# The causal mask of a state-space scan: from a TensorE product on the segment sums to a VectorE product on the scores

## The chip, the cores and the metric

The kernel runs on one NeuronCore of a Trainium2 chip. The metric is the device time of one execution in microseconds, given as the median of three runs. One more execution was recorded by the hardware profiler; all rows below are from that one, and their times count from the first instruction of its span.

## What is computed

The program is one hybrid block on 4 sequences of 1024 tokens with 128 features: a Mamba-2 layer, a mixture-of-experts layer, an attention layer and the mixture-of-experts layer again, each with its own layer norm and residual. The change touches the scan of the Mamba layer alone:

```python
def _ssd_scan(dt, A, x, Bm, Cm):
    dA = jnp.exp(dt * A[None, None, :])
    dtx = dt[..., None] * x
    def step(h, inp):
        dA_t, dtx_t, B_t, C_t = inp
        h = h * dA_t[:, :, None, None] + dtx_t[..., None] * B_t[:, None, None, :]
        y = jnp.einsum('bhpn,bn->bhp', h, C_t)
        return (h, y)
    ...
```

with 4 heads of width 64 and a state of 128. In chunked form the output of a token within its chunk of 128 tokens is a sum over the earlier tokens j of the same chunk, weighted by (B_j . C_i) times exp of the sum of dt*A over the tokens after j up to i. The first factor is a 128x128 matrix G that the heads share; the second is a 128x128 matrix for each head, the decay. Pairs in which j is later than i must count nothing: that is the causal mask.

## The kernel before

The scan (`mamba_scan`, from L299) works on units: chunk n of sequence b is unit q = 4n + b, 32 units in all. Five engines run their own queues in order and wait for one another through counting semaphores; the order of the work is written by hand as a `step` function for each engine, which says which unit each stage works on (a stage with d = 1 is one unit ahead, with d = -1 one behind). What one step holds:

- **TensorE (PE)**: `front` of the next unit (three transposes and G = B C^T, L420 and L421, into one of two PSUM banks `pT`: 384 columns of transposes and the last 128 columns G), `in_proj` (L409, one of the four 128-row slices of the convolution's input, for all four sequences, seven items ahead), `back` of the unit before (L440, L441, L444: the output within the chunk, the output from the state, the new state), `decays` of the next unit, and `outputs` (L458, L463) of units three and four back.
- **`decays` on PE** (L424 to L430): L428 makes the segment sums of all four heads, `pD = gt^T x ma`, 128x512 in fp32, which the trace shows as two passes. L429 adds the mask to the same PSUM bank: the identity times `far`, a bf16 tile that holds -FAR wherever j is later than i. `pD` is a single bank, so the next unit's L428 waits until ScalarE has read it (`decay_ready`).
- **ScalarE (ACT)**: `decays` (L515: the exponential of pD into `decay`), evacuations (`yT` L520, `all_big` L538, `xB` L509, `pre` L492), the first convolution tap (L494), squares (L529), and once in a chunk, at the end of the step with b = 1, four SiLUs of the next chunk (L502) with a load of the activation table before them and another before the next exponential.
- **VectorE (DVE)**: three convolution taps (L577), `scores` (L587: `M = decay * G`, G repeated for the four heads, read from PSUM), `from_state` (L596), `output` (L615) and `next_state` (L606, four small instructions).
- **GpSimd (POOL)**: `segments` (L645, `ma`), the gate (L654, L658) and `scaled` (L670, `xf`).

The places that matter for the steps below: PE waits in `decays` for `decay_ready` of the unit before, in `in_proj` for the third tap of the item two before it (`conv_tap`; L577 with `acc` as its output, named `m_acc` in the trace), and in `back` for `m_ready`, `xscaled`, `y2_ready` and `h_ready`. DVE's order in one step is

```python
for stage, d in ((tap(1), item), (scores, 0), (tap(2), item), (from_state, -BACK), (tap(3), item),
                 (output, -BACK), (next_state, -BACK)):
```

and `scores` waits for G (`front_psum`), for ACT's evacuation of the other part of G's bank (`xB_ready`), for the decay (`decay_ready`) and for PE's last use of `M` (`y_psum`).

Of the kernel before, what the change touches and what calls it, by code (L numbers as in the profile page):

```python
# [9 lines left out]
BF16 = mybir.dt.bfloat16  # L10
I32 = mybir.dt.int32
U32 = mybir.dt.uint32
ALU = mybir.AluOpType
# [4 lines left out]
P = 128  # L18
# [7 lines left out]
D_INNER, D_STATE, HEADDIM, SSM_HEADS, TAPS = 256, 128, 64, 4, 4  # L26
# [27 lines left out]
def alloc(nc, ctx, prefix):  # L54
    def sb(name, shape, dt=F32):
        return ctx.enter_context(nc.sbuf_tensor(f"{prefix}_{name}", shape, dt))

    def ps(name, shape, dt=F32):
        return ctx.enter_context(nc.psum_tensor(f"{prefix}_{name}", shape, dt))

    def sem(name):
        return ctx.enter_context(nc.semaphore(f"{prefix}_{name}"))

    return sb, ps, sem
# [7 lines left out]
def less(j, n):  # L72

    return max(j - n, 0) if isinstance(j, int) else j - n
# [224 lines left out]
def mamba_scan(nc, sh, args):  # L299
    X, hT, zs = sh.X, sh.hT, sh.zs  # L300
    with ExitStack() as ctx:  # L301
        sb, ps, sem = alloc(nc, ctx, "m2")
# [4 lines left out]
        ma = sb("ma", [P, 2, SSM_HEADS, P])  # L307
        decay = sb("decay", [P, 2, SSM_HEADS, P])
        xB = sb("xB", [P, NB, D_INNER + D_STATE])
        far = sb("far", [P, P], BF16)  # L310
        M = sb("M", [P, 2, SSM_HEADS, P])
        xf = sb("xf", [P, 2, XS_FORMS, SSM_HEADS, HEADDIM])
        xdt, xw, xD = xf[:, :, 0], xf[:, :, 1], xf[:, :, 2]
# [13 lines left out]
        pT = [ps(f"pT{i}", [P, 512]) for i in range(2)]  # L327
        pD = ps("pD", [P, SSM_HEADS, P])
# [2 lines left out]
        pO = ps("pO", [P, 512])  # L331

        wn_ready = sem("wn_ready")
        far_ready = sem("far_ready")
        xbc_psum = sem("xbc_psum")
        pre_ready = sem("pre_ready")
        conv_tap = sem("conv_tap")
# [5 lines left out]
        decay_psum = sem("decay_psum")  # L343
# [24 lines left out]
        BACK, GATED, TURNED, PROJECTED = 1, 2, 3, 4  # L368
# [7 lines left out]
        def index(unit):  # L376
            return unit[0] * NB + unit[1]
# [24 lines left out]
        @block.tensor  # L402
        def _(pe):
            def in_proj(item):

                n, m, _ = item
                pe.wait_ge(conv_tap, less(index(item), 1) * HIST)
                rhs = hT4[:, :, ds(n, 1), :].rearrange("p b c t -> p b (c t)")
                nc.tensor.matmul(pX[m % 2][:], sh.W_inT[:, W_CONV + m * P:W_CONV + (m + 1) * P], rhs,  # L409
                                 start=True, stop=True).then_inc(xbc_psum, 1)  # L410

            def front(unit):
                n, b, s = unit
                q, k = index(unit), b % 2
                if b == 0:
                    pe.wait_ge(xs_ready, (n + 1) * CONV_CHUNKS)
                pe.wait_ge(xB_ready, less(q, 1))
                pe.wait_ge(m_ready, less(q, 1))
                for m in range(3):
                    nc.tensor.transpose(pT[k][:, m * P:(m + 1) * P], xs[s][:, m, b, :], sh.ident[:])  # L420
                nc.tensor.matmul(pT[k][:, 3 * P:4 * P], xs[s][:, 2, b, :], xs[s][:, 3, b, :],  # L421
                                 start=True, stop=True).then_inc(front_psum, 1)

            def decays(unit):  # L424
                q, k = index(unit), unit[1] % 2
                pe.wait_ge(ma_ready, q + 1)
                pe.wait_ge(decay_ready, q)
                nc.tensor.matmul(pD[:], sh.gt[:], ma[:, k, :, :], start=True, stop=False)  # L428
                nc.tensor.matmul(pD[:], sh.ident_bf[:], far[:].unsqueeze(1).broadcast_to([P, SSM_HEADS, P]), start=False,  # L429
                                 stop=True).then_inc(decay_psum, 1)  # L430

            def back(unit):
                n, b, s = unit
                q, k = index(unit), b % 2
                pe.wait_ge(m_ready, q + 1)
                pe.wait_ge(xscaled, q + 1)
                pe.wait_ge(y2_ready, q)
                pe.wait_ge(h_ready, q + 1)
                for h in range(SSM_HEADS):
                    nc.tensor.matmul(pY[:, 0, h, :], M[:, k, h, :], xdt[:, k, h, :], start=True, stop=True)  # L440
                nc.tensor.matmul(pY[:, 1, :, :], xs[s][:, 3, b, :], H[:, b, :, :], start=True,  # L441
                                 stop=True).then_inc(y_psum, 1)
                pe.wait_ge(h_ready, q + NB)
                nc.tensor.matmul(pS[:, 0:D_INNER], xB[:, b, D_INNER:], xw[:, k, :, :], start=True,  # L444
                                 stop=True).then_inc(state_psum, 1)

            def outputs(unit):

                turn, project = exists(at(unit, -TURNED)), exists(at(unit, -PROJECTED))
                q = index(at(unit, -TURNED))  # L450
                k = at(unit, -TURNED)[1] % 2
                pe.wait_ge(yT_ready, q)
                if project:
                    pe.wait_ge(proj_ready, less(q, 1))
                if turn:
                    pe.wait_ge(y4_ready, q + 1)
                    for m in range(2):
                        t = nc.tensor.transpose(pO[:, m * P:(m + 1) * P],  # L458
                                                y4[:, k, 2 * m:2 * m + 2, :].rearrange("p h e -> p (h e)"),
                                                sh.ident[:])  # L460
                if project:
                    for m in range(2):
                        t = nc.tensor.matmul(pO[:, 2 * P:3 * P], yT[:, 1 - k, m * P:(m + 1) * P], Wn[:, m, :],  # L463
                                             start=(m == 0), stop=(m == 1))
                t.then_inc(out_psum, 1)

            def step(unit):
                for stage, d in ((front, FRONT_AHEAD), (in_proj, ITEMS_AHEAD), (back, -BACK), (decays, DECAY_AHEAD)):
                    if exists(at(unit, d)):
                        stage(at(unit, d))  # L470
                if exists(at(unit, -TURNED)) or exists(at(unit, -PROJECTED)):
                    outputs(unit)

            for j in range(ITEMS_AHEAD):
                in_proj((j // NB, j % NB, j // NB % 2))
            pe.wait_ge(far_ready, 1)
            decays((0, 0, 0))
            front((0, 0, 0))
            pe.wait_ge(wn_ready, 2)
            steps(pe, step)  # L480
# [80 lines left out]
        def _(dve):  # L561
            def tap(k):
                def stage(item):

                    j, m, odd = index(item), item[1], item[2]
                    first = HIST - k + odd * P
                    src = pre[:, m, :, first:first + P]
                    if k == 1:
                        dve.wait_ge(pre_ready, j + 1)
                        dve.wait_ge(first_tap, j + 1)  # L570
                    else:
                        dve.wait_ge(conv_tap, j * HIST + k - 1)
                    out = pX[m % 2][:]
                    if k == HIST:
                        dve.wait_ge(xs_ready, less(j, CONV_CHUNKS - 1))
                        out = acc[:, m, :, :]
                    nc.vector.scalar_tensor_tensor(out, src, sh.conv_w[:, m, TAPS - 1 - k:TAPS - k], pX[m % 2][:], ALU.mult,  # L577
                                                   ALU.add).then_inc(conv_tap, 1)
                return stage

            def scores(unit):
                q, k = index(unit), unit[1] % 2
                dve.wait_ge(front_psum, q + 1)
                dve.wait_ge(xB_ready, q + 1)
                dve.wait_ge(decay_ready, q + 1)
                dve.wait_ge(y_psum, less(q, 1))
                nc.vector.tensor_tensor(M[:, k, :, :], decay[:, k, :, :],  # L587
                                        pT[k][:, 3 * P:4 * P].unsqueeze(1).broadcast_to([P, SSM_HEADS, P]),
                                        ALU.mult).then_inc(m_ready, 1)
# [27 lines left out]
            def step(unit):  # L617
                item = ITEMS_AHEAD - 1

                for stage, d in ((tap(1), item), (scores, 0), (tap(2), item), (from_state, -BACK), (tap(3), item),  # L620
                                 (output, -BACK), (next_state, -BACK)):
                    if exists(at(unit, d)):
                        stage(at(unit, d))

            nc.vector.memset(pre[:, :, :, 0:HIST], 0.0).then_inc(hist_clear, 1)
            nc.vector.tensor_scalar(far[:], sh.gt[:], -FAR, None, ALU.mult).then_inc(far_ready, 1)
            nc.vector.memset(H[:], 0.0).then_inc(h_ready, NB)
            for m in range(2):
                nc.vector.tensor_scalar(Wn[:, m, :], sh.W_outT[:, m, :], sh.norm_w[:, m:m + 1], None,
# [69 lines left out]
FAR = 1e30  # L699
# [1622 lines left out]
```

## Time and profile before

| | us |
|---|---|
| median of three runs | 1391.19 (1390.96 to 1392.72) |
| the profiled execution, its own time | 1390.23 |
| its span, first to last instruction | 1388.5 |
| the scan within the span | from 53.9 to 238.9, 185 us |
| PE busy over the span | 1141.0 (82%) |
| DVE busy over the span | 974.1 (70%) |
| ACT busy over the span | 858.9 (62%) |
| POOL busy over the span | 587.3 (42%) |

The profile's page gives averages over four very different layers, so the scan has to be read from windows of its own. In a row of the timeline stand the start, the duration, the engine, the line, the operation, what it writes and reads, and in square brackets how long the engine idled before it and who ended the wait. A matmul's start-to-start distance is what it costs the queue of PE; its duration in the row is longer, since the end of one overlaps the start of the next.

### The profile page before, as it was taken

Reading aid. Unit: us, or ns where it says so; the run is one execution under the profiler, and the core shown is the slowest. Engines: PE = TensorE matmul, PEld = TensorE weight load, DVE = VectorE, ACT = ScalarE, POOL = GpSimd, SP = SyncE. Lnnn points to the kernel's source line nnn. Section 1 sums busy time; section 2 is a strip of 40 time slices with the busy share of each in tenths; the row PEclk is TensorE's granted clock in tenths of the full one; section 3 lists DMA queues with packets and bytes.
Section 4 is the critical chain, followed back from the end, with each engine's and each line's share of the span. In section 5 each row is a group of like instructions: output and inputs, shape, how many; then the busy total and the mean of one; then the engine's idle time right before and its main releaser. Section 6 shows DMA issues by size and latency. Waiting matters only on the chain. (4 is left out here: it accounts for less than half of the span.)

```text
span 1388.5 us, 34386 instructions
## 1 busy us (share of the span) xinstructions
PE 1141.0 (82%) x9744; PEld 797.5 (57%) x9745; DVE 974.1 (70%) x2270; ACT 858.9 (62%) x2031; POOL 587.3 (42%) x662
## 2 busy tenths in 40 slices
PE   4599997677999994546998998979998686999991
PEld 3257775557999992322333333433333656999991
DVE  4477784785666666859896997969971375666666
ACT  4579885525666663431786886868887524666660
POOL 0057786225777771102221222212222225777771
PEclk9789999587999996665998998989999787999996
DMA  4000000250111113851112111211200160111116
GB/s 115 0 1 1 0 1 1 89 201 30 51 52 51 49 50 111 241 190 25 26 37 41 26 28 36 39 27 28 48 5 2 53 237 24 51 51 51 49 53 191
DMA packets 80996, 81.95 MB, mean 59 GB/s; under 512 B 15890, under 2 KB 65682, under 8 KB 80886
## 3 DMA queue, kind: packets, MB, share of 16 engines
q1 hardware_dynamic: 64790, 55.35, 14.3%
q0 software_dynamic: 10240, 21.52, 5.3%
q10 hardware_dynamic: 5856, 3.67, 0.9%
q8 instruction: 62, 1.02, 0.3%
q14 instruction: 48, 0.39, 0.1%
HBM read 51.20 MB, written 29.23 MB: 58 GB/s over the span
## 5 line engine op out<-in xcount | busy, mean ns | idle before, releaser
L2101 DVE TENSOR_REDUCE ag_cand<-ag_pM 128x8 f32<-128x1024 f32 (+2 forms) x288 | 339.2, 1221 | 49.4 <-PE ag_pM L1928 24.3
L2057 ACT ACTIVATE ag_Pt<-ag_pS 128x512 f32<-128x512 f32 x576 | 309.6, 600 | 92.7 <-PE ag_pS L1946 86.7
L1946 PE MATMUL ag_pS<-a_q,a_k 51*128 51x512 bf16 (+3 forms) x768 | 189.4, 339 | 9.7 <-issue 8.6
L1920 PE MATMUL ag_pM<-a_k,a_q 48*128 48x128 bf16 (+3 forms) x1152 | 175.2, 292 | 22.5 <-PEq L1479 10.6
L1986 PE MATMUL ag_pO<-ag_Pt,a_vg 128*32 128x256 f32 (+2 forms) x2304 | 184.6, 398 | 6.8 <-issue 6.4
L1875 POOL TENSOR_SCALAR_AFFINE_SELECT ag_Pt<-ag_Pt 128x512 f32<-128x512 f32 (+1 forms) x96 | 75.6, 789 | 240.8 <-ACT ag_Pt L2057 239.6
L708 POOL DMA_INDIRECT f_xg<-h_rows,f_source x152 | 147.8, 972 | 58.9 <-issue 43.6
L1946 PEld LDWEIGHTS ag_pS<-a_q,a_k 51*128 51x128 bf16 x768 | 56.7, 95 | 139.0 <-ACT ag_Pt L2057 111.6
L1986 PEld LDWEIGHTS ag_pO<-ag_Pt,a_vg 128*32 128x32 f32 x2304 | 49.2, 109 | 76.0 <-issue 51.7
L1920 PEld LDWEIGHTS ag_pM<-a_k,a_q 48*128 48x128 bf16 x1152 | 65.4, 98 | 45.9 <-DVE ag_cand L2101 29.1
L1374 DVE SCALAR_TENSOR_TENSOR f2e_act_r<-f2e_pA,f2e_w,f2e_gl 128x128 f32<-128x128 f32 x228 | 66.0, 345 | 35.3 <-ACT f2e_gl L1328 35.2
L1240 POOL DMA_INDIRECT results<-f2e_yb,f_row x76 | 76.0, 1000 | 30.6 <-issue 21.7
L1240 POOL DMA_INDIRECT results<-f1e_yb,f_row x76 | 75.5, 993 | 31.2 <-issue 21.9
L1374 DVE SCALAR_TENSOR_TENSOR f1e_act_r<-f1e_pA,f1e_w,f1e_gl 128x128 f32<-128x128 f32 x228 | 66.0, 345 | 32.0 <-ACT f1e_gl L1328 31.0
L645 POOL TENSOR_TENSOR m_ma<-all_le,m_a 128x512 f32<-128x512 f32 x32 | 33.4, 1046 | 85.5 <-SPq L301 53.1
L1289 PE MATMUL f2e_pY<-f_We,f2e_act_r 128*128 x456 | 65.2, 279 | 4.2 <-DVE f2e_yb L1383 2.6
L1289 PE MATMUL f1e_pY<-f_We,f1e_act_r 128*128 x456 | 65.2, 279 | 4.1 <-DVE f1e_yb L1383 2.5
L1328 ACT ACTIVATE f2e_gl<-f2e_pG,f2e_w 128x128 f32<-128x128 f32 x228 | 66.7, 362 | 1.6 <-PE f2e_pG L1262 1.5
L1328 ACT ACTIVATE f1e_gl<-f1e_pG,f1e_w 128x128 f32<-128x128 f32 x228 | 66.7, 362 | 1.6 <-PE f1e_pG L1262 1.5
L1262 PE MATMUL f1e_pG<-f1e_xT,f1e_w 128*128 128x128 f32 x456 | 64.3, 278 | 0.0
L1262 PE MATMUL f2e_pG<-f2e_xT,f2e_w 128*128 128x128 f32 x456 | 64.1, 277 | 0.0
L1262 PE MATMUL f1e_pA<-f1e_xT,f1e_w 128*128 128x128 f32 x456 | 64.0, 277 | 0.0
(348 smaller groups left out, 2584.5 us busy)
## 6 DMA issues: line engine op xcount, KB each, us to landing
f_W<-in_We SPq DMA_DIRECT2D x8, 1152.0 KB, 10.3
qk_parts<-aq_part SPq DMA_DIRECT2D x14, 384.0 KB, 3.2
a_q<-qk_parts SPq DMA_DIRECT2D x28, 192.0 KB, 3.6
a_k<-qk_parts SPq DMA_DIRECT2D x28, 192.0 KB, 4.2
f_We<-in_We SPq DMA_DIRECT2D x8, 576.0 KB, 11.4
all_big<-results SPq DMA_DIRECT2D x16, 256.0 KB, 3.2
f2e_back<-results SPq DMA_DIRECT2D x16, 256.0 KB, 5.5
qk_parts<-aq_part SPq DMA_DIRECT2D x14, 256.0 KB, 3.4
```

Of the source, the lines that this page charges most:

```text
L708: nc.gpsimd.indirect_dma_start(sh.xg[j % UNROLL][:], None, sh.h_dram, bass.IndirectOffsetOnAxis(ap=sh.source[:, j:j + 1], axis=0)).then_in ...
L1240: nc.gpsimd.indirect_dma_start(sh.results, bass.IndirectOffsetOnAxis(ap=sh.row[:, j:j + 1], axis=0), yb[j % 2][:], None).then_inc(y_out[j ...
L1262: t = nc.tensor.matmul(p[:, k, :], w1[u][:, m * P:(m + 1) * P], xT[s][:], start=True, stop=True)
L1289: t = nc.tensor.matmul(pY[:, 0:D], act_r[s][:, k, :], sh.We2[:, ds(e, 1), k, :].rearrange("p a d -> p (a d)"), start=(k == 0), stop=(k == ...
L1328: t = nc.scalar.activation(gl[s][:, k, :], pG[s][:, k, :], ACT.Gelu, bias=w[:, BE1 + k:BE1 + k + 1])
L1374: t = nc.vector.scalar_tensor_tensor(act_r[s][:, k, :], pA[s][:, k, :], w[:, BE1 + KR + k:BE1 + KR + k + 1], gl[s][:, k, :], ALU.add, ALU. ...
L1875: nc.gpsimd.affine_select(diag, diag, pattern, ALU.is_ge, zero, base=0, channel_multiplier=-1).then_inc(masked, 1)
L1920: t = nc.tensor.matmul(pM[p][:, r, at * P:(at + count) * P], q[s][rows, j, qt * P:(qt + 1) * P], k[s][rows, j, first * P:(first + count) * ...
L1946: return nc.tensor.matmul(out[:, at * P:at * P + n], k[s][lanes, j, kt * P:(kt + 1) * P], q[s][lanes, j, tiles.start * P:tiles.stop * P], ...
L1986: t = nc.tensor.matmul(pO[32 * h:32 * h + 32, cols[0] * P:cols[1] * P], vg[s][:, key, h, :], src[:, at * P:at * P + n], start=first, stop= ...
L2057: nc.scalar.activation(Pt[u % UNIT_SLOTS][:, r, :], pS[slot][:], ACT.Exp, scale=SCALE).then_inc(s_taken, 1)
L2101: nc.vector.tensor_reduce(out, src, AX, ALU.max).then_inc(m_taken, 1)
```

## The change

TensorE no longer adds the mask to the segment sums (L429 and the tile `far` go), so the exponential gives 1 instead of 0 for pairs with j later than i. VectorE multiplies G by the 0/1 matrix `le` in place, in the last 128 columns of its PSUM bank, before `scores` reads it. The new stage `causal` stands right before `scores` in DVE's step and takes over the waits for G and for the evacuation; `scores` waits for it through the new semaphore `g_ready`.

```diff
-        far = sb("far", [P, P], BF16)
...
-        far_ready = sem("far_ready")
+        g_ready = sem("g_ready")
...
-                nc.tensor.matmul(pD[:], sh.gt[:], ma[:, k, :, :], start=True, stop=False)
-                nc.tensor.matmul(pD[:], sh.ident_bf[:], far[:].unsqueeze(1).broadcast_to([P, SSM_HEADS, P]), start=False,
-                                 stop=True).then_inc(decay_psum, 1)
+                nc.tensor.matmul(pD[:], sh.gt[:], ma[:, k, :, :], start=True, stop=True).then_inc(decay_psum, 1)
...
-            pe.wait_ge(far_ready, 1)
...
-            def scores(unit):
+            def causal(unit):
                 q, k = index(unit), unit[1] % 2
                 dve.wait_ge(front_psum, q + 1)
                 dve.wait_ge(xB_ready, q + 1)
+                G = pT[k][:, 3 * P:4 * P]
+                nc.vector.tensor_tensor(G, G, sh.le[:], ALU.mult).then_inc(g_ready, 1)
+
+            def scores(unit):
+                q, k = index(unit), unit[1] % 2
+                dve.wait_ge(g_ready, q + 1)
                 dve.wait_ge(decay_ready, q + 1)
                 dve.wait_ge(y_psum, less(q, 1))
...
-                for stage, d in ((tap(1), item), (scores, 0), (tap(2), item), (from_state, -BACK), (tap(3), item),
+                for stage, d in ((tap(1), item), (causal, 0), (scores, 0), (tap(2), item), (from_state, -BACK), (tap(3), item),
                                  (output, -BACK), (next_state, -BACK)):
...
-            nc.vector.tensor_scalar(far[:], sh.gt[:], -FAR, None, ALU.mult).then_inc(far_ready, 1)
```

DVE's queue in one step of the scan before; `m_pT` is the bank with G, `m_acc` the output of the third tap:

```order
L577 SCALAR_TENSOR_TENSOR m_pX<-m_pre,m_conv_w,m_pX 128x512 [waits m2_first_tap,m2_pre_ready]
L587 TENSOR_TENSOR m_M<-m_decay,m_pT 128x512 [waits m2_decay_ready,m2_y_psum,m2_xB_ready,m2_front_psum]
L577 SCALAR_TENSOR_TENSOR m_pX<-m_pre,m_conv_w,m_pX 128x512 [waits m2_conv_tap]
L596 TENSOR_TENSOR m_y<-m_pY,m_exp_cum 128x256 [waits m2_y2_ready,m2_y_psum]
L577 SCALAR_TENSOR_TENSOR m_acc<-m_pre,m_conv_w,m_pX 128x512 [waits m2_xs_ready,m2_conv_tap]
L615 TENSOR_TENSOR m_y<-m_y,m_pY 128x256 [waits m2_y3_ready,m2_y1_ready]
L606 SCALAR_TENSOR_TENSOR m_H<-m_H,m_exp_last,m_pS 128x64 [waits m2_state_psum,m2_h_ready,m2_y_psum]
```

The same step of the changed kernel (its lines are numbered a little differently):

```order
L573 SCALAR_TENSOR_TENSOR m_pX<-m_pre,m_conv_w,m_pX 128x512 [waits m2_first_tap,m2_pre_ready]
L582 TENSOR_TENSOR m_pT<-m_pT,all_le 128x128 [waits m2_xB_ready,m2_front_psum]
L589 TENSOR_TENSOR m_M<-m_decay,m_pT 128x512 [waits m2_y_psum,m2_decay_ready,m2_g_ready]
L573 SCALAR_TENSOR_TENSOR m_pX<-m_pre,m_conv_w,m_pX 128x512 [waits m2_conv_tap]
L598 TENSOR_TENSOR m_y<-m_pY,m_exp_cum 128x256 [waits m2_y2_ready,m2_y_psum]
L573 SCALAR_TENSOR_TENSOR m_acc<-m_pre,m_conv_w,m_pX 128x512 [waits m2_xs_ready,m2_conv_tap]
```

One instruction of 128 columns has come in between the first tap and the scores; it does not wait for the decay, and the scores behind it wait for it.

## Rows read from the trace of the kernel before

**Rows 1.** Windows: busy us (instructions) of PE, PEld, DVE, ACT, POOL; TensorE clock; DMA.

```profile
54.00:74.00 20.00, 12.09 (x14) 3.72 (x15) 14.66 (x22) 11.51 (x19) 2.23 (x2) 0.59 0.00 0
...
155.00:176.00 21.00, 20.92 (x121) 15.41 (x120) 17.26 (x42) 18.42 (x43) 16.32 (x17) 1.00 0.00 0
...
212.00:224.00 12.00, 11.57 (x76) 9.39 (x75) 7.05 (x22) 6.59 (x23) 11.22 (x13) 1.00 0.01 2
```

**Rows 2.** Timeline of PE over one round of four units.

```profile
153.25 1.10 PE L428 MATMUL m_pD<-m_ma,all_gt 128*128 128x512 f32 x2 [0.15 <-ACT m_decay L515]
...
155.69 1.12 PE L409 MATMUL m_pX<-m_hT,m_W_inT 128*128 x2
...
158.41 1.02 PE L428 MATMUL m_pD<-m_ma,all_gt 128*128 128x512 f32 x2
...
163.32 1.02 PE L428 MATMUL m_pD<-m_ma,all_gt 128*128 128x512 f32 x2
164.18 0.38 PE L429 MATMUL m_pD<-m_far,all_ident_bf 128*128 128x512 bf16 x1
164.40 0.38 PE L458 MATMUL m_pO<-all_ident,m_y 128*128 128x128 f32 x2
...
165.61 1.02 PE L409 MATMUL m_pX<-m_hT,m_W_inT 128*128 x2
...
173.38 1.10 PE L428 MATMUL m_pD<-m_ma,all_gt 128*128 128x512 f32 x2
```

**Rows 3.** Timeline of ACT in the same round.

```profile
164.60 0.60 ACT L515 ACTIVATE m_decay<-m_pD 128x512 f32<-128x512 f32 x1 [1.38 <-PE m_pD L429]
...
166.21 1.28 ACT L502 ACT_TABLE_LOAD   x1
...
172.64 0.60 ACT L515 ACTIVATE m_decay<-m_pD 128x512 f32<-128x512 f32 x1
```

**Rows 4.** Timeline of DVE in the same round.

```profile
153.31 0.69 DVE L587 TENSOR_TENSOR m_M<-m_decay,m_pT 128x512 f32<-128x512 f32 x1 [1.24 <-ACT m_decay L515]
...
154.90 0.74 DVE L577 SCALAR_TENSOR_TENSOR m_acc<-m_pre,m_conv_w,m_pX 128x512 f32<-128x512 f32 x1
...
163.19 0.42 DVE L596 TENSOR_TENSOR m_y<-m_pY,m_exp_cum 128x256 f32<-128x256 f32 x1 [0.53 <-PE m_pY L441]
...
168.11 0.42 DVE L596 TENSOR_TENSOR m_y<-m_pY,m_exp_cum 128x256 f32<-128x256 f32 x1 [0.82 <-PE m_pY L441]
...
171.44 0.76 DVE L577 SCALAR_TENSOR_TENSOR m_pX<-m_pre,m_conv_w,m_pX 128x512 f32<-128x512 f32 x1 [1.15 <-ACT m_pX L494]
```

**Rows 5.** Groups of instructions by line and shape, 54 to 240 us.

```profile
L587 DVE TENSOR_TENSOR m_M<-m_decay,m_pT 128x512 f32<-128x512 f32 x32 | 21.8, 682 | 14.3 <-ACT m_decay L515 12.8 <-ACT m_xB L509 1.5
...
L596 DVE TENSOR_TENSOR m_y<-m_pY,m_exp_cum 128x256 f32<-128x256 f32 x32 | 13.5, 421 | 14.6 <-PE m_pY L441 14.5
...
L429 PE MATMUL m_pD<-m_far,all_ident_bf 128*128 128x512 bf16 x32 | 12.4, 387 | 0.0
...
L626 DVE TENSOR_SCALAR m_far<-all_gt 128x128 bf16<-128x128 f32 x1 | 0.2, 208 | 0.0
```

**Rows 6.** Timeline, start of the scan: DVE, PE and its weight loads.

```profile
74.52 1.92 PE L428 MATMUL m_pD<-m_ma,all_gt 128*128 128x512 f32 x2
...
78.58 0.69 DVE L587 TENSOR_TENSOR m_M<-m_decay,m_pT 128x512 f32<-128x512 f32 x1 [1.51 <-ACT m_xB L509]
...
80.77 0.30 PEld L409 LDWEIGHTS m_pX<-m_hT,m_W_inT 128*128 128x128 f32 x2 [0.30 <-DVE m_acc L577]
```

**Rows 7.** Timeline, first and last wait of a round, then the scan's end.

```profile
92.55 1.10 PE L428 MATMUL m_pD<-m_ma,all_gt 128*128 128x512 f32 x2 [0.24 <-ACT m_decay L515]
...
211.60 1.09 PE L428 MATMUL m_pD<-m_ma,all_gt 128*128 128x512 f32 x2
...
225.75 0.60 ACT L515 ACTIVATE m_decay<-m_pD 128x512 f32<-128x512 f32 x1 [2.07 <-PE m_pD L429]
...
227.36 0.73 POOL L658 TENSOR_TENSOR m_y<-m_y,m_zs 128x256 f32<-128x256 f32 x1 [1.21 <-ACT m_sq L529]
```

## The prediction

> **What bounds the kernel now.** The change touches the scan alone, so I read windows of the scan first, then one round of it engine by engine, then its two ends. [...] Four units make a round of one chunk, from one L428 that waits for ACT's exponential to the next: 153.25 to 173.38, 20.13 us [rows 2]. Within it the reader should see three stretches with three bounds:
>
> - From 153.25 to 155.69 **DVE leads**. Both M and L428 start on the same event, the end of ACT's exponential; behind M come the second tap, L596 and the third tap, which ends at 154.90 + 0.74 = 155.64 [rows 4], and PE's L409, which waits for it, starts at 155.69. In an undisturbed unit L409 comes 2.29 us after L428 (163.32 to 165.61), here 2.44 [rows 2]; with 0.08 for L428's longer first pass (1.10 against 1.02) the wait is only 0.07 us.
> - From 155.69 to the end of the second L429 after it, 164.18 + 0.38 = 164.56, **PE leads**: unit after unit with no wait, 4.91 us each (158.41 to 163.32) [rows 2]. ACT idles 1.38 us for it and begins at 164.60 [rows 3].
> - From 164.60 **ACT leads**: this exponential, the evacuations, the table load at 166.21, four SiLUs, evacuations, another table load, and the next exponential, which ends at 172.64 + 0.60 = 173.24 [rows 3]; PE's next L428 follows at 173.38. Those 8.64 us hold no wait for PE. PE alone would have come after two units, at 163.32 + 2 x 4.91 = 173.14, so it stands 0.24 us.
>
> **What goes.** L429 costs PE's queue 164.40 - 164.18 = 0.22 us, not the 387 ns of its row, which overlap what follows [rows 2, 5]. There are 32 of them; 32 x 0.22 would be 7.0 us. By the three stretches, of the four in a round:
>
> - the one behind 153.25 gains nothing: L409 still waits for DVE's third tap, and PE's wait there grows from 0.07 to 0.29;
> - the one behind 158.41 gains 0.22: it lies in PE's stretch;
> - the one behind 163.32 gains 0.22: ACT's wait now ends with L428, whose row ends 1.02 after its start, instead of 0.86 + 0.38 = 1.24;
> - the one behind 168.23, the next unit, gains nothing: ACT leads there, and PE's wait before the next L428 grows from 0.24 to 0.45 us.
>
> That is 0.43 us (0.44 before rounding) for a round. From the first such wait, 92.55, to the last, 211.60, there are six rounds [rows 7]: **6 x 0.43 = 2.6 us**.
>
> **What comes in.** The product G x le is 128 columns wide, one operand in PSUM, the result in PSUM. No such row exists. The nearest are the products with one PSUM operand: 682 ns for 512 columns and 421 for 256 [rows 5], so 261 ns for 256 more, and 421 - 130 = **290 ns** for 128. Bounds: 208 ns, the one row of 128 columns, without PSUM, and 421, the row of twice the width [rows 5]. M then needs its result, so it cannot start within the product's last 0.08 us, as DVE's neighbours do; I add 0.03 and take 0.32 us a unit. Where does it lie?
>
> - In the unit of each round whose M waits for ACT, DVE idles 1.24 us between the first tap and M [rows 4]. The product waits for G and its evacuation, which are long done, not for the exponential, so it runs in that idle time. M starts when it did, and the DVE stretch keeps its 2.44 us: this is why the product costs nothing where DVE leads.
> - In the other three units it is 0.32 us each on DVE, which idles 0.53, 0.82 and 1.15 us behind them [rows 4], 2.50 in all against 0.96. Nobody waits for M there: PE uses it a unit later. Those idles shrink and cover it. Without them the round would grow by what they lack.
>
> At the start there is no such cover: the first M waits 1.51 us for ACT's evacuation of G's bank, the product waits for the same, and L409 waits for the third tap behind M [rows 6]. There +0.32 us falls on PE, and the next pD ends 0.22 earlier: +0.1 us net. `far` itself (0.2 us on DVE) goes from a time when DVE waits for ACT: nothing.
>
> At the end, behind 211.60, POOL is busy 11.22 of 12 us [rows 1], so I give PE's units nothing there. The last exponential waits 2.07 us for PE's L429, and the gate on POOL waits for ACT behind it [rows 7]: that L429 going is 0.22 us.
>
> **The sum** is -2.6 + 0.1 - 0.2 = -2.7 us. The profiled execution took 1390.23, 0.96 under the median shown, so 1387.5 for it and 1391.19 - 2.7 = **1388.5 us** for the median. What can be told from no change is about 0.2%, 2.8 us: the forecast sits on that edge. The product at 208 or 421 ns moves the sum by 0.1 to 0.2 either way (through the start, and at 421 ns through smaller idles), the end may give up to 0.3 more if POOL does not hold PE: 2.4 to 3.0 us. The three runs before lie 1.8 us apart, which is the larger part of my range.
>
> [...] In rows 1 PE holds the granted clock of 1.00 with short stops in each round, here 0.07 and 0.24 us. After the change they are 0.29 and 0.45. [...] No row here shows a stop of this size costing the clock.
>
> **The rivals.**
>
> 1. *PE bounds everywhere; all 32 count.* For: 20.92 of 21 us [rows 1]. Against: the two waits in each round end on ACT and DVE. It would be -7.0 us, 1384.2. Chance 0.06.
> 2. *The gain is swallowed.* ACT's stretch is fixed at 8.64 us; if it grows by as much, or reaches further back than I read it, the two gains of 0.22 go. For: ACT has the second highest busy time [rows 1]. Against: its 1.38 us of waiting for L429 [rows 3]. It would be between -1 and +0.3 us (the start's loss alone), about 1391. Chance 0.14.
> 3. *DVE becomes the bound (slower).* Its own work in a round is 20.13 - (0.53 + 0.82 + 1.15 + 1.24) = 16.39 us [rows 4]. Four products and their waits fit while 16.39 + 4c is below the new round of 19.70, so to c = 0.83 us; at c = 0.94 the round is 20.13 again, and each 0.1 us above costs 0.4 a round. It would need a product in place in PSUM to take longer than M with four times its columns (682 ns). At 1.1 us: 20.79 - 20.13 = 0.66 x 6 = +4, 1395. Chance 0.04.
> 4. *The clock falls (slower).* At the lower level the two passes of L428 took 1.92 us [rows 6], in a window whose clock is 0.59 [rows 1], against 1.02, so a unit of PE would take some 9.4 instead of 4.7. One such unit in each of six rounds: +28 - 2.7, about 1416. Chance 0.02.
>
> **How the numbers follow.** My forecast has 0.74, and as it lies at 2.7 of 2.8 us I split it evenly between faster and no change: 0.37 and 0.37. Faster: 0.37 + 0.06 = 0.43. Same: 0.37 + 0.14 = 0.51. Slower: 0.04 + 0.02 = 0.06. The range takes in the forecast with the spread of runs (1387.0 to about 1390) and most of the second rival, to 1391.2; it leaves out rivals 1, 3 and 4 and the edge of the second, under 0.2.
>
> **What would show it.** In the changed kernel: (a) L428 to L458 start to start 0.86 us; (b) the new product's row about 290 ns (208 to 421), and in one unit of four it lies ahead of an idle of some 0.9 us before M; (c) the round from a waiting L428 to the next 19.7 us, with ACT's stretch still 8.64 and the PE stretch 0.43 shorter; (d) L409 2.44 us behind the waiting L428 as before; (e) DVE's idles for L441 near 0 to 0.5; (f) the clock 1.00 from 95 to 224. The prediction is wrong if the scan shortens by over 4 us (rival 1), if ACT's stretch grows (2), if DVE shows no idle in a round (3), or if (f) fails (4).

## The result and the profile after

The changed kernel takes 1380.38 us (median of 4 runs, 1376.77 to 1382.73) against 1391.08 for the kernel before in the same session: ratio 0.992, 95% interval 0.9904 to 0.9935, so 9 to 13 us faster where 2.7 was forecast. The profiled execution is the one of 1376.77 us, the shortest of the four; its span is 1375.0 us against 1388.5, 13.5 less. Of these the scan (first to last row of its tiles: 233.7 us before, 230.4 now) gives 3.3. The attention over groups (first to last row of the tiles whose names begin with ag: 444.8 before, 434.7 now) gives **10.1**, though no line of it was changed.

**The scan.** The windows again, with the columns of [rows 1], for the same stretches of the work:

```profile
52.90:72.90 20.00, 10.23 (x12) 2.77 (x12) 13.75 (x22) 11.63 (x20) 2.11 (x2) 0.67 0.00 0
154.00:175.00 21.00, 20.74 (x116) 15.20 (x115) 18.79 (x50) 18.97 (x44) 16.81 (x18) 1.00 0.00 0
210.00:222.00 12.00, 11.47 (x75) 9.74 (x75) 7.68 (x25) 5.93 (x19) 11.77 (x13) 1.00 0.00 1
```

The second row is what to read: DVE went from 17.26 to 18.79 us and PE still fills its window at the granted clock 1.00. PE's timeline, the first waiting L427 of the six rounds, one round, and the last of the six, answers to [rows 2, 7]:

```profile
93.06 1.10 PE L427 MATMUL m_pD<-m_ma,all_gt 128*128 128x512 f32 x2 [0.24 <-ACT m_decay L511]
...
152.14 1.10 PE L427 MATMUL m_pD<-m_ma,all_gt 128*128 128x512 f32 x2 [0.16 <-ACT m_decay L511]
...
154.48 1.12 PE L408 MATMUL m_pX<-m_hT,m_W_inT 128*128 x2
...
161.89 1.02 PE L427 MATMUL m_pD<-m_ma,all_gt 128*128 128x512 f32 x2
162.75 0.38 PE L455 MATMUL m_pO<-all_ident,m_y 128*128 128x128 f32 x2
...
171.74 1.10 PE L427 MATMUL m_pD<-m_ma,all_gt 128*128 128x512 f32 x2 [0.25 <-ACT m_decay L511]
...
209.01 1.09 PE L427 MATMUL m_pD<-m_ma,all_gt 128*128 128x512 f32 x2
```

A round is 171.74 - 152.14 = 19.60 us, six are 209.01 - 93.06 = 115.95 against 119.05 [rows 7]: 3.1 less. DVE's timeline around the same round's two ends answers to [rows 4], ACT's to [rows 3]:

```profile
150.86 0.29 DVE L582 TENSOR_TENSOR m_pT<-m_pT,all_le 128x128 f32<-128x128 f32 x1
152.09 0.69 DVE L589 TENSOR_TENSOR m_M<-m_decay,m_pT 128x512 f32<-128x512 f32 x1 [0.93 <-DVE m_pT L582]
...
165.08 0.69 DVE L589 TENSOR_TENSOR m_M<-m_decay,m_pT 128x512 f32<-128x512 f32 x1
```

```profile
162.95 0.60 ACT L511 ACTIVATE m_decay<-m_pD 128x512 f32<-128x512 f32 x1 [1.16 <-PE m_pD L427]
...
170.99 0.60 ACT L511 ACTIVATE m_decay<-m_pD 128x512 f32<-128x512 f32 x1
```

The product takes 0.29 us, ahead of an idle time of 0.93 us before M: hidden there, as forecast. ACT's stretch is 170.99 + 0.60 - 162.95 = 8.64 us, unchanged.

**The attention.** TensorE's loop over the groups makes four turns of three groups, so it returns (branches back to its first instruction) three times. PE's timeline of the kernel before across the first return:

```profile
750.65 0.64 PE L1986 MATMUL ag_pO<-ag_Pt,a_vg 128*32 128x256 f32 x8
754.19 0.60 PE L1946 MATMUL ag_pS<-a_q,a_k 51*128 51x512 bf16 x1 [2.90 <-issue]
...
755.30 1.06 PE L1986 MATMUL ag_pO<-ag_Pt,a_vg 128*32 128x256 f32 x2
758.68 0.65 PE L1986 MATMUL ag_pO<-ag_Pt,a_vg 128*32 128x256 f32 x3 [2.32 <-issue]
```

PE stops twice, and both times waits for nothing that the profile shows ("issue"): 2.90 us at the return, then, a few matmuls on, in the middle of L1986's eight, 2.32 us. The same place now:

```profile
751.94 0.38 PE L1947 MATMUL ag_pS<-a_q,a_k 51*128 51x512 bf16 x1 [2.91 <-issue]
...
754.31 0.85 PE L1987 MATMUL ag_pO<-ag_Pt,a_vg 128*32 128x384 f32 x1
755.44 0.86 PE L1987 MATMUL ag_pO<-ag_Pt,a_vg 128*32 128x384 f32 x4 [0.28 <-issue]
```

The first stop is the same, the second is 0.28 us and comes later in the code. PE's waits from 700 to 1000 us, before and then after (us in total, times, longest):

```profile
PE ag_pS L1946 <- issue: 8.6, 3, 3.1
PE ag_pO L1986 <- issue: 6.4, 3, 2.4
```

```profile
PE ag_pS L1947 <- issue: 8.9, 3, 3.2
PE ag_pO L1987 <- issue: 0.3, 1, 0.3
```

That is 6.1 us of the 10.1. The rest is put down to the clock. Windows behind the first return, before and then after:

```profile
753.10:763.20 10.10, 6.69 (x39) 2.12 (x40) 2.45 (x2) 2.29 (x4) 0.64 (x1) 0.50 0.30 63
```

```profile
753.60:756.90 3.30, 3.02 (x18) 0.67 (x16) 1.43 (x2) 1.17 (x2) 0.64 (x1) 0.50 0.18 29
756.90:827.00 70.10, 66.03 (x836) 27.70 (x833) 64.68 (x67) 58.15 (x113) 16.26 (x31) 1.00 0.14 27
```

TensorE runs at a granted clock of 0.50 for 10.1 us behind the two stops, and for 3.3 behind the one. Behind the other two returns it is 10.2 us each before and 6.8 each now: some 13.6 us less at a clock of 0.50, which by estimate can be worth up to half of that, 6.8 us. The 4.0 that are left lie within that estimate; no run sets the clock apart from the stops.

The place where PE runs out can be counted in the trace's records of its queue, where a bf16 matmul is two instructions (weight load, matmul) and an fp32 one four (in 32 units L429 has 32 matmuls and 32 weight loads, L428 64 and 64). From the loop's first instruction up to the second stop it is 17 in before, 65 now. The 48 between them are the 24 mask matmuls that stood ahead of this loop in TensorE's code, with their weight loads (a loop in the scan runs eight of them twice, which makes 32 in the trace). The trace has the transfers of code too: queue q8 carries 62 packets of kind "instruction" with 1.02 MB, so 16 KB each (it is TensorE's: with TensorE's loop alone written out, in an experiment below, it carries 52). They lie in the stops: in before one packet ends at 752.42 us and the next, begun at 755.79, at 757.32, and TensorE goes on at 754.19 and 758.68; now they end at 750.38 and (begun at 752.73) 754.02, and it goes on at 751.94 and 755.44. Each stop ends 1.4 to 1.8 us behind a packet, and the second packet starts only after TensorE has gone on from the first stop. At each return the branch itself (COMPARE_BRANCH, L1791) takes 3.28 to 3.71 us in before, and one packet falls within it. How many instructions a packet holds shows where no code comes twice: with TensorE's loop written out, q8 starts 37 packets from 628.47 to 1050.28 us (the first of them not counted), while TensorE's queue goes through 9,477 records, 256 a packet. Such a stretch of code is called a block from here on. That the two places, 17 and 65 behind the loop's first instruction, are the end of its block is a reading of these numbers, which the experiments test.

### The profile page after: what moved, and what is told of

Same layout as the page of the kernel before. It is cut to its first block and busy times, and to the rows that moved or that the text cites. A ratio compares the mean times of both kernels' runs of the same rounds, so it can differ in the third digit from the quotient of the medians.

```text
span 1375.0 us, 34355 instructions
## 1 busy us (share of the span) xinstructions
PE 1132.7 (82%) x9712; PEld 792.6 (58%) x9713; DVE 981.0 (71%) x2301; ACT 858.3 (62%) x2031; POOL 586.8 (43%) x662
## 3 DMA queue, kind: packets, MB, share of 16 engines
q8 instruction: 62, 1.02, 0.3%
```

## The experiments

**Theory 1** (place): the loop's first instruction stands 17 ahead of the end of a 256-instruction block in before and 65 in the change, by the counts above. After each return PE uses up that rest while the next block is on its way; with 17 it runs dry, with 65 hardly. **Theory 2**: the shorter scan moves all later work against the clock. All comparisons are with the kernel before in the same session.

### The place of the loop

The loop pinned to a place in its block, slot 239 of 256 in the change and slot 191 in the kernel before:

```diff
-            with eng.Fori(0, turns) as i:
+            head = {} if eng is not nc.tensor else dict(head_slot={eng.engine: 239})
+            with nc.Fori(0, turns, engines=bass.OrderedEngineSet([eng.engine]), **head) as i:
```

> The changed kernel, in which the first instruction of TensorE's attention loop is pinned to slot 239 of its block of 256 instructions, 17 slots ahead of the block's end, where the loop stands in the kernel before by a count of its instructions (24 matmuls and their weight loads, 48 instructions, later than in the changed kernel). Scan untouched. Theory 1 (place of the loop in the code): at each of three returns of the loop the second stop of TensorE is back (2.1 us each, about 2 matmuls of L1988 after the first stop), the low-clock stretch behind it is again near 10 us, the attention loop takes 444.8 us as before instead of 434.7, and the total is about 1388 us, 2.5 to 3.5 below the kernel before. Theory 2 (the shorter scan shifts all later work against the clock): attention stays at about 435 us, total about 1380, 0.8% below the kernel before.

> The kernel before, with its scan and both mask products as they were, in which the first instruction of TensorE's attention loop is pinned to slot 191 of its block, 65 slots ahead of the block's end, where it stands in the changed kernel. Theory 1 (place of the loop in the code): the second stop at each of three returns shrinks from 2.1 to about 0.3 us, the low-clock stretch behind it from 10 to 3 to 7 us, the attention takes about 435 us, and the total is 1381 to 1384, 7 to 10 below the kernel before, with a scan of 233.7 us as before. Theory 2 (the shorter scan): attention 445 us and a total of 1391, as before.

Change at the old place: 1388.59 us, ratio 0.9979 (0.997 to 0.9988), or 2.7 below before. The second stops are back, at each return 17 records behind the loop's first instruction:

```profile
PE ag_pS L1948 <- issue: 9.1, 3, 3.3
PE ag_pO L1988 <- issue: 7.7, 3, 3.4
```

Before at the new place (slot 191): 1385.91 us, ratio 0.9971 (0.9959 to 0.9983) with 119.06 us for the six rounds, so nothing of the scan in it; the three returns have 0.2 us of second stops in all. The time is 2 us more than was expected. In both runs the clock rose some 46 us after the attention's first row (42 in the change), which by estimate costs up to 2 us in the first turn. The pin need not be the reason: the kernel before with a hint, further below, has no pin and shows 46 too.

So the same places without a pin, by more instructions on TensorE ahead of the loop:

```diff
+            for _ in range(48):
+                pe.sem_inc(pad, 1)
             groups(pe, body)
```

> The changed kernel with 48 semaphore increments on TensorE's queue ahead of the attention, where TensorE waits about 10 us anyway: as many instructions as the 24 mask matmuls and their weight loads took, so that the attention's loop stands where it did before, 17 instructions ahead of a block's end, and is entered without the branch that the pinned slot of the first experiments brought. Theory 1 (place of the loop): second stops of about 2 us after each return, attention near 445 us, total 1388 (before minus the scan's 3). Theory 2 (time or clock): attention as in the changed kernel, total 1380.

> The kernel before, masks and scan as they were, with 24 more instructions (semaphore increments) on TensorE's queue ahead of the attention: its loop then begins 7 instructions behind a block's start, 249 ahead of its end. Theory 1: no second stop at any return, low clock 3 to 7 us behind each, attention at most 435 us, total 1381 to 1384, though TensorE has more instructions than before. Theory 2: 1391 as before.

> The changed kernel with 80 semaphore increments ahead of the attention: its loop begins 15 instructions behind a block's start, 241 ahead of its end, instead of 65. Theory 1: the changed kernel stands at the edge (0.3 us left of a second stop in its profiled run, up to 1.8 in one return of the kernel without a mask), so the runs come closer together and the median falls to 1376 to 1379. Theory 2: 1380 to 1381.

Measured: 1395.55 (ratio 1.0024, 1.0015 to 1.0033), 1384.55 (0.9944, 0.993 to 0.9958) and 1390.00 (0.9984, 0.9972 to 0.9996). All three miss, the second by 0.55 us, because the padding was costed at nothing and stands behind the attention's first matmuls, where it holds PE up. The run with 80:

```profile
665.33 0.58 PE L1948 MATMUL ag_pS<-a_q,a_k 51*128 51x512 bf16 x1 [11.69 <-issue]
```

and its waits from 700 to 1000 us:

```profile
PE ag_pS L1948 <- issue: 8.6, 3, 3.0
```

11.69 us here, 6.68 with 48, 3.0 with 24: 0.13 to 0.15 us an increment. Less that, by estimate, the three would stand at 1388.9, 1381.5 and 1378.3, where theory 1 put them. And at the three returns the runs with 24 and 80, whose loops begin near a block's start, have no second stop at all, and 59 packets in q8 instead of 62, one less a return: a turn of 1,973 records that begins 17 or 65 ahead of a block's end reaches into nine blocks of 256, one that begins 241 or 249 ahead into eight. The run with 48 has three second stops (5.8 us), each 17 records behind the loop's first instruction as in before, and its loop is entered without a branch: TensorE's queue has four of them at the loop's line (COMPARE_BRANCH, L1793), one a turn, where the run pinned to slot 239 has five, the first at 677.64 us (0.17 us) ahead of the first turn; with slot 191 it is at 680.95 (0.30 us).

> As the changed kernel with 48 increments, but these stand at the very start of TensorE's part of the attention, where it waits 10.6 us for the first operands; in the run before they stood behind its first matmuls and cost 6.7 us of their own. Theory 1 (place of the loop): attention 444 to 447 us, second stops near 2 us at each return, total 1387 to 1389.5. Theory 2: 1380.

1395.48 us, ratio 1.0028 (1.0019 to 1.0038), second stops of 7.4 us in all. The price of the padding missed again: PE's first wait of the attention became 17.95 us from 9.78 in the change, so the increments did not run under that wait but came on top of it, at 0.17 us each. Less those 8, 1387 by estimate. Theory 2 is out: the scan was the short one in four of these kernels and the long one in two, and the second stops went with the place alone.

### The hint, and the loop written out

```diff
+            hint = eng is nc.tensor
+            with nc.Fori(0, turns, engines=bass.OrderedEngineSet([eng.engine]), hint_back_edge=hint) as i:
```

> The changed kernel with a prefetch hint for the taken branch at the end of TensorE's attention loop (one more instruction in each turn). Theory 1: if the hint brings the target's block in before the branch, the first stops (2.9 us at each of three returns) go as well, and with them the low-clock stretches: attention 420 to 426 us, total 1366 to 1372. If it brings nothing: 1380. Theory 2 says nothing of it beyond the 9 us of the stops themselves: 1371.

> The changed kernel with TensorE's attention loop written out (no return on TensorE; the other engines keep their loops). Theory 1: no stop of 2.9 us, no second stop, and no low-clock stretch behind them, at any of the three places: attention 418 to 424 us, total 1360 to 1367, below the 1371 of the hint, which left 1.7 us at each return. If code that comes in straight order cannot keep up either, stops appear elsewhere and the total stays above 1371.

> The kernel before, with both mask products, and the hint on TensorE's attention loop as in the changed kernel's run with it (1371.0). Theory 1 (place of the loop): with the hint the place no longer matters, so only the scan's 3.1 us part the two kernels: attention 429 to 431 us, total 1373 to 1375.5. If the change had another part in the attention's gain: 1378 or more.

> The changed kernel with the hint on TensorE's and on ACT's attention loop. If the 1.2 to 1.9 us that stayed at each return are ACT's own return (its row there waits 2 to 2.8 us with nothing else late): they go, with part of the low clock behind them: total 1362 to 1367. If they belong to the hint's own lateness on TensorE: 1371 as before.

The hint is one more instruction in each turn, in the trace at the turn's start (BRANCH_PREFETCH_HINT, four in all, 0.03 to 0.06 us each). It gave 1371.02 us, 0.9852 (0.9837 to 0.9867). PE's first stop went from 2.9 to under 1.9, with another releaser, and ACT's row at the first return shows why (PE's waits, ACT's timeline):

```profile
PE ag_pS L1948 <- ACT ag_Pt L2059: 5.0, 3, 1.8
```

```profile
751.28 1.09 ACT L2059 ACTIVATE ag_Pt<-ag_pS 128x512 f32<-128x512 f32 x2 [2.79 <-issue]
```

ACT's own loop returns at the same time and waits 2.79 us for "issue". TensorE's loop written out gave 1370.77, above its range, and left the same wait for ACT (1.2 to 1.9 us): the return next in line. With a hint for ACT too: **1368.03 us, 0.9826 (0.981 to 0.9841)**, ACT waits for "issue" at no return any more, and the clock no longer falls between 662 and 1044 us:

```profile
749.00:767.00 18.00, 16.12 (x195) 6.86 (x192) 15.80 (x18) 13.86 (x27) 4.76 (x10) 1.00 0.24 46
662.00:1044.00 382.00, 356.81 (x4421) 147.49 (x4420) 321.28 (x333) 314.76 (x609) 92.44 (x169) 1.00 0.16 31
```

```profile
PE ag_pO L1988 <- issue: 1.7, 3, 0.7
```

That is 1 us above its range; what is left on PE is the second stop, at the same matmuls (now L1988) as in the change. Before with the hint missed its 1373 to 1375.5: 1376.94, 0.9877 (0.9855 to 0.9899), 5.9 above the change with the hint (another session; by the ratios 3.5). Of these 3.1 are the scan. Its trace has no first stops and second stops of 5.4 us at the three returns (and 0.85 behind the loop's end). The branch takes 0.34 to 0.38 us at the returns, where before's took 3.28 to 3.71, and the first packet behind the first return starts at 755.00 us, ahead of the second stop, which ends at 757.41. So with the hint PE goes on at once with the code at the loop's start, and still waits where the next block begins. The place still shows in the trace; what it costs there, 0.4 us by the ratios or 2.8 by the times, the two sessions leave open.

### The scan's parts

> The kernel before with VectorE's product on G added and TensorE's mask product kept, so the mask is applied twice. Prediction's reading: the product is hidden behind ACT's exponential in one unit of four and by DVE's idle time in the others, and costs 0.3 us at the scan's start: the scan 233.7 to 234.2 us, total 1391 to 1392, attention as before (TensorE's code is not moved). Rival (DVE bounds the scan once it has the product): the round grows by up to 4 x 0.3 = 1.2 us, the scan by 7, total 1398.

> The changed kernel without the product: no causal mask at all, so the upper half of each chunk's scores stays in. TensorE's code is that of the changed kernel. Prediction's reading: the product is hidden, so that its going gives the 0.3 us at the scan's start and nothing in the rounds: round 19.6 us, scan 230.0 to 230.5, total within 0.1% of the changed kernel, about 1380. Rival (the product holds up the round): the round falls below 19.4 us and the scan below 229.

Product added, both masks kept: 1392.45, ratio 1.0001 (0.9991 to 1.0012), just above the range; six rounds 118.41 us, **0.64 less** than before. No mask: 1381.46, 0.9928 (0.9915 to 0.9942); six rounds 116.50, 0.55 **more** than the change. So L429's going is 119.05 - 116.50 = 2.55 us, where 2.6 was forecast, and the product does not cost 0 in the rounds, it gives 0.6. Where it comes from shows in M and the waiting matmul (L428 in before, L429 here) of the run with the product added, against 153.31 and 153.25 in before [rows 2, 4]:

```profile
154.72 0.69 DVE L594 TENSOR_TENSOR m_M<-m_decay,m_pT 128x512 f32<-128x512 f32 x1 [0.93 <-DVE m_pT L587]
```

```profile
154.77 1.10 PE L429 MATMUL m_pD<-m_ma,all_gt 128*128 128x512 f32 x2 [0.16 <-ACT m_decay L516]
```

M starts 0.05 ahead of PE's matmul instead of 0.06 behind it. In before M has four waits, and on DVE's queue one instruction that only waits (for y_psum and xB; L586, from 153.21 to 153.26 us) stands between the wait for the exponential and M at 153.31. The product takes two of the waits with it.

```diff
+                dve.wait_ge(decay_ready, q + 1)
                 dve.wait_ge(front_psum, q + 1)
                 dve.wait_ge(xB_ready, q + 1)
-                dve.wait_ge(decay_ready, q + 1)
```

> The kernel before; only the order in which M's four waits are written is changed, so that the wait for ACT's exponential stands on M itself and no wait instruction is left behind it on VectorE's queue (before: one that waits for y_psum and xB stands between). The six rounds took 119.05 us before, 118.41 with the product added and both masks kept, 116.50 with no mask, 115.94 in the change. Theory A (the product gives 0.1 us a round because it takes two of M's waits with it, so that one wait instruction of some 0.1 us no longer stands behind the exponential): M starts 0.1 to 0.2 us earlier against L428, six rounds 118.1 to 118.5, attention unmoved, total 1390 to 1391. Theory B (the product itself, or G written by VectorE, makes M start earlier): 119.05 as before.

> The changed kernel with M's wait for the exponential put on M itself, and the wait for the product ahead of it. Theory A: M starts some 0.05 to 0.1 us earlier still, and as L408 waits for VectorE's third tap in that unit (2.34 us behind the waiting L427, 2.07 where nothing holds it) the round falls from 19.59 to 19.5: six rounds 115.3 to 115.7, total 1379.5 to 1380. Theory B: 115.94 as in the change.

Before with this edit: six rounds 118.12 us, 0.93 less, with M 0.11 ahead of L428; total 1391.32, ratio 0.9998 (0.9989 to 1.0008), too little for the runs to show. The change with it: six rounds 115.70, 0.25 less, with M 0.11 ahead of L427 instead of 0.05; total 1380.96, 0.993 (0.9906 to 0.9954). Both totals lie above their ranges, the rounds inside them. Theory A holds for the rounds: without the product, the order of the waits alone gives 0.93 us, some 0.16 a round in before, and 0.04 a round in the change, where the product had taken the larger part already.

> The changed kernel with hints on TensorE's, ACT's and VectorE's attention loops and with M's wait for the exponential put on M itself in the scan. Scan: six rounds 115.7 instead of 115.94. Total 0.2 us below the run with two hints if VectorE's return is hidden behind the others, 1 to 3 us below it if VectorE's return was next; 1360 to 1367.

1369.88 us, 0.9832 (0.9809 to 0.9856), above the range and not told from the run with two hints: the rounds took 115.75, and VectorE's hint shows no gain.

## Why the prediction was wrong

The step that failed is its first: **"The change touches the scan alone"**, and so only the scan was read. The 24 matmuls that go from TensorE's code ahead of the attention, 48 instructions, moved the attention's loop by as many in its block. That was worth 10.1 us in the profiled pair, whose second run is the shortest of its four, and by the timed medians 10.7 less the scan's 3.1, about 7.6; it has no term in the sum, which put everything outside the scan at nothing. The order of TensorE's instructions and the pairs of stops at 751 and 756 us were there to be read beforehand. With the loop put back to its old place the change is worth 2.7 us, the forecast's own number; that is partly luck, as the scan's own trace gave 3.3 and two of its terms were mis-sized (below).

Point by point in the scan:

- (a) L427 to L455 is 0.86 us (161.89 to 162.75). Right.
- (b) The product takes 0.29 us and lies ahead of 0.93 us of idle time. Right.
- (c) The round is 19.60 us against 19.7, ACT's stretch 8.64. Right but for the 0.1 us of (d).
- (d) L408 starts 154.48 - 152.14 = 2.34 us behind the waiting L427, not 2.44. Wrong: the sum let M start when it did, and M starts 0.1 us earlier (0.05 ahead of the waiting matmul, not 0.06 behind it). Part of L429's gain in that unit, costed at nothing, thereby counts.
- (e) L598's idle time for PE's matmul fell to 6.9 us in all, from the 14.6 of the same line in before [rows 5], with none left inside that round. Right.
- (f) The clock is 1.00 in the scan's windows. Right, and the fourth rival is out with it: stops of 0.16 and 0.25 us in each round cost no clock.

The terms: rounds -3.1 (forecast -2.6: L429's going gave 2.55, the other 0.55 is the earlier M); start 93.06 - 74.90 = 18.16 against 18.03, +0.1 as forecast. At the end, PE's units from the last waiting matmul to the last L427 give 0.27 us (12.88 before, 12.61 now), where the sum had nothing and its range up to 0.3; the last exponential follows 1.05 us behind that matmul against 1.27, the 0.2 forecast. The first rival (-7.0 in the scan) is out, though its 1384.2 lay nearer to the time: L429 gave 2.55 us in the rounds, as the three stretches said. The second is out, since ACT's stretch is still 8.64. The third is out, since DVE keeps idle time in every round.

## What to carry to other kernels

Here 48 instructions that went from TensorE's code in the scan moved its loop in the attention, from 17 to 65 ahead of a block's end, and by the timed medians some 7.6 us went with it, beside the scan's own 3.1. Where the trace has stops for "issue" at a loop's return, look whether a second one follows a few instructions on, and count the loop's place before costing an edit elsewhere; a branch hint on each engine whose loop returns there took most of it away here (1380.38 to 1368.03 us). And put the wait that ends last on the instruction itself: it gave 0.9 us in the rounds here, though the total did not show it.

## What was not expected of the hardware

- A return of TensorE's loop (1,973 to 1,995 instructions a turn in the trace's records) stopped it for 2.7 to 3.5 us without a hint and brought packets of code again (62 in q8, 52 with the loop written out); with 17 instructions left to a block's end a second stop of 1.2 to 3.4 us followed, with 241 or 249 none. At 65 instructions the second stop varied: 0.3 us in one return of the change, 1.8 in one without a mask (third return), which may be why runs of one kernel differ by 6 us.
- TensorE's clock fell to 0.50 for 3 to 10 us behind each return with stops of 2.7 us and more; with none over 0.7 us it stayed at 1.00 for 382 us.
- A semaphore increment on TensorE's queue took 0.13 to 0.17 us where nothing hid it.
